# Expert tiles of 384 rows in place of 512 in a routed feed-forward layer behind graph attention

## The edit

A tile has 384 rows, three blocks of 128, in place of 512 and four. The number of tiles that can be needed at most becomes 50 (before 39), and the first 24 of them (before 16) use only rows of the first 24 graphs. What reads or writes a whole 2 KB bank of PSUM in the expert stage now takes its first 384 columns. Every product, copy, GELU and split of a tile, the row load and the blank rows get shorter by a quarter, and scatters and transposes go from four to three a tile; the weight blocks of 512 KB are loaded once for each tile as before.

```diff
--- before.py
+++ after.py
@@ -21,11 +21,11 @@
 TILES = TOK // P
 T2 = 2 * T
 ROW = D + 2
-W = 512
+W = 384
 Q = W // P
-SLOTS = TOK * K // W + E - 1
+SLOTS = (TOK * K + E * (W - 1)) // W
 GA = 24
-NA = 16
+NA = 24
 NB = SLOTS - NA
 E1 = E + 1
 PAD_ROWS = (E - 1) * W
@@ -196,7 +196,7 @@
         early.close()
         gTh = sb("gTh", [P, 2, C, W], F32R)
         gTl = sb("gTl", [P, 2, C, W], F32R)
-        U = bank[2:2 + C]
+        U = [u[:, 0:W] for u in bank[2:2 + C]]
 
         def ready(eng, name, g):
 
@@ -631,9 +631,9 @@
                 for c in range(C):
                     hi, lo = [W1now[:, b, k, c * P:(c + 1) * P] for k in range(2)]
                     freed(pe, "gelu_done", i * C + c, C)
-                    nc.tensor.matmul(U[c][:], hi, xTh[:, b, :], start=True, stop=False)
-                    nc.tensor.matmul(U[c][:], hi, xTl[:, b, :], start=False, stop=False)
-                    nc.tensor.matmul(U[c][:], lo, xTh[:, b, :], start=False, stop=True).then_inc(s["up_ps"], 1)
+                    nc.tensor.matmul(U[c], hi, xTh[:, b, :], start=True, stop=False)
+                    nc.tensor.matmul(U[c], hi, xTl[:, b, :], start=False, stop=False)
+                    nc.tensor.matmul(U[c], lo, xTh[:, b, :], start=False, stop=True).then_inc(s["up_ps"], 1)
 
             def turn_y(i):
                 ready(pe, "yt_sb", i)
@@ -650,9 +650,9 @@
                     hi, lo = [W2now[:, b, c, k, :] for k in range(2)]
                     if c % 2 == 0:
                         ready(pe, "g_lo", i * 2 + c // 2)
-                    nc.tensor.matmul(bank[6][:], hi, gTh[:, b, c, :], start=(c == 0), stop=False)
-                    nc.tensor.matmul(bank[6][:], hi, gTl[:, b, c, :], start=False, stop=False)
-                    m = nc.tensor.matmul(bank[6][:], lo, gTh[:, b, c, :], start=False, stop=(c == C - 1))
+                    nc.tensor.matmul(bank[6][:, 0:W], hi, gTh[:, b, c, :], start=(c == 0), stop=False)
+                    nc.tensor.matmul(bank[6][:, 0:W], hi, gTl[:, b, c, :], start=False, stop=False)
+                    m = nc.tensor.matmul(bank[6][:, 0:W], lo, gTh[:, b, c, :], start=False, stop=(c == C - 1))
                 m.then_inc(s["down_ps"], 1)
 
             for j in range(SLOTS + 3):
@@ -782,20 +782,20 @@
                 ready(act, "xt_ps", i)
                 if i >= 2:
                     act.wait_ge(s["up_ps"], (i - 1) * C)
-                nc.scalar.activation(xTh[:, i % 2, :], bank[i % 2][:], ACT.Copy).then_inc(s["xt_hi"], 1)
+                nc.scalar.activation(xTh[:, i % 2, :], bank[i % 2][:, 0:W], ACT.Copy).then_inc(s["xt_hi"], 1)
 
             def gelu(i, e):
                 for c in range(C):
                     ready(act, "up_ps", i * C + c)
                     if c % 2 == 0:
                         freed(act, "g_lo", i * 2 + c // 2)
-                    nc.scalar.activation(g_sb[:, c, :], U[c][:], ACT.Gelu, bias=bT[:, bass.ds(e * C + c, 1)]
+                    nc.scalar.activation(g_sb[:, c, :], U[c], ACT.Gelu, bias=bT[:, bass.ds(e * C + c, 1)]
                                          ).then_inc(s["gelu_done"], 1)
 
             def y_bias(i, e):
                 ready(act, "down_ps", i)
                 freed(act, "y_ps", i)
-                nc.scalar.activation(yT[:, i % 2, :], bank[6][:], ACT.Identity, bias=bT[:, bass.ds(e + E * C, 1)]
+                nc.scalar.activation(yT[:, i % 2, :], bank[6][:, 0:W], ACT.Identity, bias=bT[:, bass.ds(e + E * C, 1)]
                                      ).then_inc(s["yt_sb"], 1)
 
             experts = {}
@@ -1118,7 +1118,7 @@
                 ready(dve, "xt_hi", i)
                 if i >= 2:
                     dve.wait_ge(s["up_ps"], (i - 1) * C)
-                dve.tensor_tensor(xTl[:, b, :], bank[b][:], xTh[:, b, :].bitcast(F32), ALU.subtract
+                dve.tensor_tensor(xTl[:, b, :], bank[b][:, 0:W], xTh[:, b, :].bitcast(F32), ALU.subtract
                                   ).then_inc(s["xt_lo"], 1)
 
             def split_g(i, half):
@@ -1136,7 +1136,7 @@
                 ready(dve, "y_ps", i)
                 if o >= 0:
                     dve.wait_ge(tile_out[o % RING], (o // RING + 1) * 16 * Q)
-                dve.tensor_tensor(ys[:, i % YRING, :, :], bank[7][:].rearrange("p (q d) -> p q d", d=D),
+                dve.tensor_tensor(ys[:, i % YRING, :, :], bank[7][:, 0:W].rearrange("p (q d) -> p q d", d=D),
                                   xt[:, b, :, D:D + 1].to_broadcast([P, Q, D]), ALU.mult).then_inc(s["y_scaled"], 1)
 
             for j in range(SLOTS + 3):
```

## What the kernel has to compute

```python
x = x + gnn(layernorm(x), adj)          # 32 graphs x 256 nodes x 128; attention in each graph
xf = layernorm(x).reshape(-1, 128)      # 8192 tokens
top_w, top_i = top_k(xf @ Wg + bg, 2)   # 2 of 8 experts for each token
w_dense = sum(one_hot(top_i) * softmax(top_w)[..., None], axis=1)
for e in range(8):
    h = gelu(xf @ W1[e] + b1[e])        # 128 -> 512
    out = out + w_dense[:, e:e + 1] * (h @ W2[e] + b2[e])   # 512 -> 128
x = x + out                             # all in float32
```

## Where the time went without the edit

| what | value |
|---|---|
| time, median of 3 runs | 529.97 us (527.97 to 530.92) |
| the profiled execution's own time | 531.54 us |
| its span | 529.8 us, 9765 instructions |
| PE (TensorE products) busy | 409.4 us (77%) |
| PEld (weight loads) busy | 334.0 us (63%) |
| DVE (VectorE) busy | 406.2 us (77%) |
| ACT (ScalarE) busy | 324.7 us (61%) |
| POOL (GpSimd) busy | 342.1 us (65%) |
| DMA moved | 102.25 MB, mean 193 GB/s |
| scatters of expert output (line 478), first and last start | 242.1 and 489.2 us |
| PE busy from 380 to 420 us | 40.00 of 40 us |

### Profiler output for the unedited kernel

How to read it: one execution, slowest core, us unless ns; L and a number is a source line. 1 busy time by engine, 2 the same in 40 slices (tenths; PEclk the granted TensorE clock), 3 DMA queues, 4 the chain that set the end, 5 groups by cost and what they waited for, 6 DMA issues and landing times.

```text
span 529.8 us, 9765 instructions
## 1 busy us (share of the span) xinstructions
PE 409.4 (77%) x2315; PEld 334.0 (63%) x2315; DVE 406.2 (77%) x1400; ACT 324.7 (61%) x757; POOL 342.1 (65%) x341
## 2 busy tenths in 40 slices
PE   1776788778687786599999899999999999992000
PEld 0555666656566565478887788888888888871000
DVE  2678898899689997578887787888888888871544
ACT  2899897799689984176665566666555555650000
POOL 4454677667747777777777757777777767777000
PEclk9999898899889997589999999999999999997555
DMA  6742343333333495745888967776667777620898
GB/s 195 221 129 63 115 113 112 112 118 113 112 90 105 128 171 147 255 158 203 286 280 243 304 221 244 255 246 235 234 235 247 242 256 245 234 101 0 300 379 271
DMA packets 66932, 102.25 MB, mean 193 GB/s; under 512 B 9159, under 2 KB 45685, under 8 KB 65856
## 3 DMA queue, kind: packets, MB, share of 16 engines
q1 hardware_dynamic: 47136, 45.94, 29.3%
q10 hardware_dynamic: 10656, 38.80, 20.6%
q0 software_dynamic: 9088, 16.94, 10.2%
HBM read 35.64 MB, written 26.93 MB: 118 GB/s over the span
## 4 chain that ended last, share of the span: by engine, by line
POOL 27%; issue 21%; DMA 8%; DVE 4%; PE 1%; ACT 1%; POOLq 1%; SPq 0%; DVEq 0%; ACTq 0%
POOL expert_out L478 22%; DMA Wstage<-expert_out 4%; POOL routed_rows L463 4%; DMA expert_out<-Wstage 2%; DMA Wstage<-routed_rows 1%; DVE X L1159 1%; DVE X L1161 1%; POOLq L478 1%; ACT Wstage L792 1%; DVE gTh L1129 0%; DVE relu_sb L897 0%; DVE Wstage L1139 0%; PE bank L624 0%; POOLq L71 0%; PE bank L537 0%
## 5 line engine op out<-in xcount | busy, mean ns | idle before, releaser
L478 POOL DMA_INDIRECT expert_out<-Wstage x156 | 185.1, 1187 | 63.6 <-issue 58.5
L463 POOL DMA_INDIRECT routed_rows<-rows,slot x128 | 131.7, 1029 | 58.5 <-issue 36.7
L792 ACT ACTIVATE Wstage<-bank,bT 128x512 f32<-128x512 f32 x156 | 105.0, 688 | 1.8 <-PE bank L636 0.6
L1131 DVE TENSOR_TENSOR gTl<-Wstage,gTh 128x1024 fp32r<-128x1024 f32 x78 | 96.8, 1241 | 2.7
L798 ACT ACTIVATE Wstage<-bank,bT 128x512 f32<-128x512 f32 x39 | 26.9, 689 | 98.8 <-PE bank L655 98.8
L1129 DVE CAST gTh<-Wstage 128x1024 fp32r<-128x1024 f32 x78 | 62.4, 800 | 23.9 <-ACT Wstage L792 23.9
L634 PE MATMUL bank<-xTh,W1now 128*128 128x512 f32 x156 | 65.4, 419 | 0.0
L653 PE MATMUL bank<-gTh,W2now 128*128 128x512 f32 x156 | 64.7, 415 | 0.0
L636 PE MATMUL bank<-xTh,W1now 128*128 128x512 f32 x156 | 62.0, 398 | 0.0
L635 PE MATMUL bank<-xTl,W1now 128*128 128x512 f32 x156 | 61.5, 394 | 0.0
L655 PE MATMUL bank<-gTh,W2now 128*128 128x512 f32 x156 | 61.4, 394 | 0.0
(11 more groups left out here) (142 smaller groups left out, 883.0 us busy)
## 6 DMA issues: line engine op xcount, KB each, us to landing
W1now<-W1hl ACTq DMA_DIRECT2D x37, 512.0 KB, 3.1
W2now<-W2hl ACTq DMA_DIRECT2D x37, 512.0 KB, 3.7
Wstage<-routed_rows SPq DMA_DIRECT2D x39, 260.0 KB, 3.7
adj_sb<-in_adj_dram SPq DMA_DIRECT2D x32, 256.0 KB, 3.0
Wstage<-expert_out SPq DMA_DIRECT2D x8, 1024.0 KB, 9.0
X<-in_x_dram SPq DMA_DIRECT2D x32, 128.0 KB
Wstage<-in_L_ffn_W_dram SPq DMA_DIRECT2D x16, 256.0 KB, 4.3
out_dram<-X SPq DMA_DIRECT2D x8, 512.0 KB, 6.9
```

The source lines that it names most:

```text
L463: pool.indirect_dma_start(xs, bass.IndirectOffsetOnAxis(ap=slot[:, b, t, k:k + 1], axis=0), rows[:, b, t, k, :], None).then_inc(rows_sent[ ...
L478: pool.indirect_dma_start(ytok, bass.IndirectOffsetOnAxis(ap=xt[:, b, q, D + 1:D + 2].bitcast(I32), axis=0), ys[:, i % YRING, q, :], None, ...
L792: nc.scalar.activation(g_sb[:, c, :], U[c][:], ACT.Gelu, bias=bT[:, bass.ds(e * C + c, 1)]).then_inc(s["gelu_done"], 1)
L1131: dve.tensor_tensor(gTl[:, b, c, :], g_sb[:, c, :], gTh[:, b, c, :].bitcast(F32), ALU.subtract).then_inc(s["g_lo"], 1)
```

## Timing with the edit

Slower: a run takes 3.5% more time than it did.

The kernel with tiles of 384 rows took 550.68 us in the median of 4 runs (547.60 to 552.37), beside 530.44 us for the kernel before on the same chip: a ratio of 1.0354, 95% interval 1.0312 to 1.0397. It is 3.5% slower. The profiled execution took 552.0 us, its span is 550.3 us. Ratios and intervals are estimated from the fast runs of both kernels, and so differ by some tenths of a per cent from the quotients of the medians, which are taken over all runs and include a slow one (over 1.5% above the fastest) of the kernel before and one of the kernel with half weight loads.

What follows compares the result with a forecast made beforehand. The prediction took TensorE to bound the expert stage's tile period. From 530 us it took 3 for less work and 1.8 for the shorter end, added 1 for traffic: about 526 us, 8 times in 10 between 519 and 534.

Steps and rivals of the forecast that it cites:

- TensorE sets the period before: Expert stage, about 240 to 480 us: TensorE has no idle time, 40.00 of 40 us busy, so the 6.39 us tile period is its own.
- TensorE would need 4.93 us a tile: Expert stage: 24 shorter products save 1.28 us and two fewer transposes 0.18, leaving about 4.93 of 6.39 us a tile.
- That leaves about 4.93 us a tile. 50 tiles then take 246.5 us: Expert stage: 50 tiles at TensorE's new period take 246.5 us, where 39 take 249.2.
- less work would save about 3 us: Expert stage: rows worked on fall from 19,968 to 19,200, saving about 3 us, while each product keeps its fixed part.
- the shorter end 1.8: Behind the last tile: one scatter less, about 1.3 us, and three shorter operations, together perhaps 0.5 us.
- GpSimd and VectorE would follow: Expert stage: three scatters of 1.19 us each and some idle fit in 4.93 us; VectorE's work is about 4.3 us a tile.
- more traffic would cost 1 us: Weight loads: eleven more of each 512 KB pair raise traffic from 233 to about 280 GB/s, put at 1 us.
- The way to the other side that I named: Expert stage: weight loads, semaphores and VectorE's in-order waits add 0.25 us to each of 50 tiles, near 538 us.

## Looking back

### Why the prediction was wrong

The prediction said 526 us (519 to 534), slightly faster; measured were 550.7 us beside 530.4, 3.5% slower. The main cause is that six row buffers no longer cover the loop of one buffer: each is held from the load of its rows until the last scatter (GpSimd's indirect DMA that stores the tile's results) has landed, and only then can the tile six later be loaded into it. A smaller tile shortens the six periods, while the load (3.0 us in the median, before 3.7) shrinks little and the scatter's landing (3.3 us, before 2.9) grows. TensorE waited 22.3 us for rows from 240 to 480 us, and 2.5 us in the kernel before. With 8 buffers in place of 6, and nothing else changed, the kernel with tiles of 384 rows took 521.0 us, 2.0% less than the kernel before on the same chip (interval 1.3% to 2.7%).

- That TensorE sets the period before: right. From 380 to 420 us it was busy 40.00 of 40 us. But busy times say only who is limiting now. The next limit stood 0.6 us below the period of 6.39: by an estimate from the trace, the rows of the kernel before were in their buffer only some 1.7 us before they were needed.
- That TensorE would need 4.93 us a tile: right. Where it doesn't wait, the first down products of two tiles start at 399.99 and 404.87 us, 4.88 apart. With 8 buffers, where it never waits for rows, the mean period over the stage is (456.3 - 220.7) / 49 = 4.81 us.
- "That leaves about 4.93 us a tile. 50 tiles then take 246.5 us": this is the step that failed. It took what TensorE needs for what the stage would take, and put the wait for the rows at nothing. I looked at the busy time of the engines, and all of them did fit; I did not follow a row buffer around. In the loop that I followed afterwards, three periods and 2.4 us pass from a tile's transposes to its transposes back, and 14.05 us more until the buffer's next tile can start; six periods must cover that, so each is at least 5.5 us. The measured mean is 5.43. The stage from the first tile's transposes to the last's took 266.3 us, where 49 periods of 4.93 are 242.
- That less work would save about 3 us and the shorter end 1.8: too small rather than wrong, as the kernel with 8 buffers shows. There the last scatter starts at 478.2 us where it started at 489.2 before, 11 us sooner, of which 0.12 us a tile less than forecast (4.81 for 4.93) is 5.9.
- That GpSimd and VectorE would follow: right. VectorE's longest operation took 0.958 us (0.97 forecast), all its work came to about 4 us a tile (4.3 forecast), and with 8 buffers both keep up at 4.81 us a tile. GpSimd has nothing to spare there: its records of the scatters and the gaps of 0.30 us between them fill the time.
- That more traffic would cost 1 us: the term was of the wrong kind. With 8 buffers, halving the weight loads changed 521.0 to 520.6 us. With 6 it changed 550.7 to 532.4 us, because the transfers of the loop are longer under the full traffic (in the loops that ended in a wait the row load took 3.40 us in place of 2.91, the last scatter's landing 4.57 in place of 3.94), and only three of the six periods are left over from the pipeline to take them up: a microsecond more in the loop is a third of one more in every one of 50 tiles.
- The way to the other side that I named (a period longer by weight loads, semaphores and VectorE's in-order waits, 538 us) had the outcome, a period that is not TensorE's, with the wrong owner and half the size: 0.25 us a tile where 0.50 were measured (5.43 for 4.93). From 240 to 480 us the kernel after shows no wait of TensorE for VectorE.

Where the 30.7 us between the kernels of 384 rows with 6 and with 8 buffers (stage lengths 266.3 and 235.6 us) went: 22.3 us are TensorE's waits for rows. The rest is mostly clock, by estimate from the granted clock: 0.96 from 300 to 380 us and 0.91 from 460 to 480 us take about 5 us of work, and 0.70 in place of 0.86 from 220 to 240 us takes about 3. The lower level came after waits: in the kernel with 6 buffers the granted clock is 0.83 from 300 to 310, from 360 to 370 and from 470 to 480 us, and 1.00 in the rest of these stretches, and in each of the three, or just ahead of it, TensorE had stood for rows, for 2.79, 1.94 and 2.22 us. The Trainium skill, in "TensorE: Matmul & The Clock Gate", section "What's actually happening", says that the throttled clock is the default and that activity releases it; the traces agree so far as the kernel with 8 buffers, without waits, is granted 1.00 all the way from 240 to 460 us. But a wait alone did not decide it: another one of 2.22 us, at 277 us, and the nine shorter ones left the granted clock at 1.00.

The Trainium skill, in "DMA: Bandwidth & Descriptors", section "Anatomy of one DMA — SWDGE (gpsimd) path", puts the fixed cost of such a transfer at about 2.0 us whatever its size, most of it the receipt of the write. The traces agree in kind: a scatter of one block of 128 rows never landed in less than 2.1 us before and 2.3 after, in the median 2.9 and 3.3. Such a part of the loop does not shrink with the tile.

### What to carry to other kernels

Before a tile is made smaller, follow one buffer of each ring once around, from its load to the event that frees it, and compare the sum with the number of buffers times the new period; fixed latencies stay while the period shrinks, and busy shares don't show it. If the ring is too short, the loss per tile is the lack divided by the periods that are left over (the buffers less the tiles in the pipeline), and then any added latency, traffic included, is paid in part in every tile. The smaller tile also frees memory, so the ring can often be lengthened in the same change: 8 buffers of 384 rows take the space of 6 of 512, and turned 3.5% slower into 2.0% faster.

### What the runs showed of the hardware

- One row buffer less with tiles of 512 rows cost 115 us (532.5 to 647.6 us), of which 75 are TensorE's waits for rows. For the rest, its granted clock in the stage fell to between 0.83 and 0.88.
- The DMA engines at a share of 0.96 and 334 GB/s for 40 us left TensorE at 40.00 of 40 us. A nearly full DMA did not slow this pipeline once its buffers were deep enough.
- GpSimd's record of one scatter got longer although each still writes 128 rows: the median went from 0.986 us with tiles of 512 rows to 1.330 with 384 and 6 buffers and 1.418 with 8. With 8 buffers it is occupied back to back (32.38 us busy and 26 gaps of 0.30 us in 40 us), yet TensorE never waits for it. It does not fall behind either: the first scatter of a tile starts 3.16 to 3.19 us after VectorE's weighing of that tile, in each of the first 48 tiles. When VectorE has little left to do, behind the last products, the records are short again: the last nine take 0.98 us each. Whether the long ones contain waiting, for VectorE or something else, or the calls were really slower, was not tried.
